# Three waits between two stages: the fc2 bias, the padding's last piece and the first fetch

## The diff under test

The scaling of fc2's bias moves ahead of GpSimd's last send. The tail of the rows is no longer written by GpSimd in two pieces behind the sends, but by SyncE in one, behind its four padding writes, counted by `s_padw`. The first fetch waits for nine padding writes and no longer for `s_add`, so not for the tail of `out`; GpSimd's first add still waits for that.

```diff
-        ADD0 = 64
+        ADD0 = 32
...
             write_padding(eng, range(0, E1, 2))
+            eng.dma_start(rows[E1 * REGION:E1 * REGION + SLOTS, :].rearrange("(s p) d -> p s d", p=P), pad).then_inc(s_padw, 16)
             for u in range(U):
                 eng.wait_ge(s_scat[u], LAST[u] * 2 * T * 16)
                 eng.wait_ge(s_store[u], 16 + LAST[u] * 16)
             eng.wait_ge(s_table, 1)
-            eng.wait_ge(s_padw, 16 * E1)
-            eng.wait_ge(s_add, ADD0)
+            eng.wait_ge(s_padw, 16 * E1 + 16)
...
                 elif name == "send":
 
+                    if i * U + u == B - 1:
+                        eng.wait_ge(s_b2, 16)
+                        eng.tensor_scalar(fc2b, fc2b, SZ, 0.0, ALU.mult, ALU.add).then_inc(s_b2s, 1)
                     eng.wait_ge(s_slot[u], at(i, 1, 1))
...
             run_graphs("gpsimd", step)
 
-            eng.wait_ge(s_b2, 16)
-            eng.tensor_scalar(fc2b, fc2b, SZ, 0.0, ALU.mult, ALU.add).then_inc(s_b2s, 1)
             eng.wait_ge(s_pad, 1)
             for s in range(2):
                 eng.dma_start(out[TOK + s * P:TOK + (s + 1) * P, :], pad[:, s, 0:D]).then_inc(s_add, 16)
-                eng.dma_start(rows[E1 * REGION + s * P:E1 * REGION + (s + 1) * P, :], pad[:, s, :]).then_inc(s_add, 16)
```

## What the kernel has to compute

```python
    def _L1_ffn_ref(x, router_w, router_b, fc1_w, fc1_b, fc2_w, fc2_b):
        ...
        topk_val, topk_idx = jax.lax.top_k(logits, TOP_K)          # TOP_K = 2
        weights = jax.nn.softmax(topk_val, axis=-1)
        ...
        h1, h2 = jnp.split(h, 2, axis=-1)
        a = jax.nn.silu(h1) * h2
        y = jnp.einsum('bteh,edh->bted', a, fc2_w) + fc2_b
        out = jnp.einsum('bted,bte->btd', y, cw)
        return out
    x = x + _L0_gnn_ref(_layernorm(x, axis=-1), adj, ...)
    x = x + _L0_ffn_ref(_layernorm(x, axis=-1), ...)
    x = x + _L1_gnn_ref(_layernorm(x, axis=-1), adj, ...)
    x = x + _L1_ffn_ref(_layernorm(x, axis=-1), ...)
```

## The kernel as it stood

| | |
|---|---|
| time, median of 3 | 1740.18 us |
| profiled execution: its time, its span | 1740.9 us, 1738.6 us |
| TensorE busy in the span | 1568.2 us, 90% |
| VectorE, ScalarE, GpSimd busy | 1302.8, 1007.8, 602.3 us |
| granted TensorE clock, mean | 0.93 of full speed |
| TensorE idle ahead of the first tile's transposes | 24.41 us |

### Its profile

One profiled execution on the slowest core, in us unless ns is written; L12 is line 12 of the kernel. 1 busy time (PEld: TensorE's weight loads), 2 busy tenths in 40 slices (PEclk: granted clock), 3 DMA queues, 4 the chain that ended last, 5 costly groups with the idle time before them and its releaser, 6 DMA issues.

```text
span 1738.6 us, 36444 instructions
## 1 busy us (share of the span) xinstructions
PE 1568.2 (90%) x10576; PEld 1187.8 (68%) x10577; DVE 1302.8 (75%) x4155; ACT 1007.8 (58%) x2144; POOL 602.3 (35%) x645
## 2 busy tenths in 40 slices
PE   5789889989989989989999986399999999999996
PEld 3466566565565565665666654289999999999996
DVE  4689899899899899889888786356666666666664
ACT  3466666667667667667666654155555555555553
POOL 1232353353353353343133122323333333333333
PEclk9889889889889889889989987699999999999998
DMA  5211221221221231222011051424344344443443
GB/s 160 73 55 50 79 92 53 76 94 55 74 93 55 74 95 54 73 80 73 14 62 38 1 207 38 112 47 64 61 68 65 61 64 63 67 66 61 64 68 46
DMA packets 91249, 121.62 MB, mean 70 GB/s; under 512 B 9619, under 2 KB 70163, under 8 KB 91030
## 3 DMA queue, kind: packets, MB, share of 16 engines
q1 hardware_dynamic: 53126, 72.49, 13.8%
q0 software_dynamic: 26848, 36.54, 12.7%
q10 hardware_dynamic: 11184, 11.48, 2.0%
HBM read 67.10 MB, written 53.37 MB: 69 GB/s over the span
## 4 chain that ended last, share of the span: by engine, by line
PE 80%; DVE 15%; ACT 2%; DMA 1%; issue 1%; POOL 1%; SPq 0%; POOLq 0%; DVEq 0%; ACTq 0%
PE bank L916 22%; PE bank L831 12%; PE bank L933 11%; PE bank L855 10%; PE bank L870 4%; PE bank L821 4%; PE bank L813 3%; PE bank L758 3%; DVE top L1140 2%; PE bank L852 2%; DVE top L1156 2%; PE bank L899 2%; DVE xn L1144 2%; PE bank L878 2%; DVE stage L1165 1%
## 5 line engine op out<-in xcount | busy, mean ns | idle before, releaser
L916 PE MATMUL bank<-xt,f1h 128*128 128x256 f16 x2272 | 377.8, 273 | 3.3 <-DVE xt L1316 3.3
L560 POOL DMA_INDIRECT out<-whx,tsel x142 | 221.4, 1559 | 392.3 <-ACT whx L707 314.1
L916 PE MATMUL bank<-xt,late 128*128 128x256 f16 x1136 | 310.5, 273 | 0.0
L1332 DVE SCALAR_TENSOR_TENSOR S<-bank,bsel,S 128x256 f32<-128x256 f32 x284 | 137.3, 483 | 152.6 <-ACT S L693 152.6
L916 PEld LDWEIGHTS bank<-xt,f1h 128*128 x2272 | 222.8, 98 | 30.3 <-issue 4.0
L693 ACT ACTIVATE S<-bank,bsel 128x256 f32<-128x256 f32 x284 | 134.1, 472 | 109.6 <-PE bank L916 109.4
L933 PE MATMUL bank<-f2h,xn 128*128 x1136 | 197.5, 273 | 0.0
L831 PE MATMUL bank<-whx,S 128*128 128x256 f32 x704 | 183.8, 408 | 1.2 <-ACT S L644 0.6
L707 ACT ACTIVATE whx<-whx,gsel 128x256 f32<-128x256 f32 x142 | 64.5, 501 | 167.1 <-DVE whx L1351 167.1
L933 PE MATMUL bank<-late,xn 128*128 x568 | 154.8, 273 | 0.0
L831 PEld LDWEIGHTS bank<-whx,S 128*128 128x128 f32 x704 | 139.0, 207 | 23.1 <-issue 4.1
(11 more groups left out here) (274 smaller groups left out, 3595.5 us busy)
## 6 DMA issues: line engine op xcount, KB each, us to landing
pay<-rows SPq DMA_DIRECT2D x72, 265.0 KB, 2.8
adj<-in_adj SPq DMA_DIRECT2D x16, 1024.0 KB, 7.6
late<-in_f SPq DMA_DIRECT2D x24, 512.0 KB, 4.1
low_d<-late SPq DMA_DIRECT2D x24, 256.0 KB, 4.4
xin<-in_x SPq DMA_DIRECT2D x11, 512.0 KB, 5.3
out<-xr ACTq DMA_DIRECT2D x11, 512.0 KB, 2.9
late<-low_d SPq DMA_DIRECT2D x8, 512.0 KB, 7.4
late<-in_x SPq DMA_DIRECT2D x5, 512.0 KB, 5.3
```

The source lines that it names most:

```text
L560: eng.indirect_dma_start(out, bass.IndirectOffsetOnAxis(tsel[:, q, s:s + 1], 0), ys[q][:, s, :], None, compute_op=ALU.add).then_inc(s_add, 16)
L916: ins = eng.matmul(pmm[c][:, half * SLOTS:(half + 1) * SLOTS], w[:, bass.ds(e, 1), k, f:f + P].rearrange("p e f -> p (e f)"), gxh[v][:, s, ...
L1332: eng.scalar_tensor_tensor(av[c], pmm[c][:, SLOTS:2 * SLOTS], bsel[:, v, HC + c:HC + c + 1], th[c], ALU.add, ALU.mult).then_inc(s_av, 1)
```

## A guess before measuring

The prediction took the first fetch between the stages to set the end, with everything behind it following. Its terms, 4.0 - 0.6 = 3.4 us gained, gave 1736.8 us, with 8 chances in 10 for 1734.8 to 1738.9.

## Timing with the edit

Change in run time: +1.3%.

The kernel after the change takes 1762.44 us (median of 4 runs, 1760.74 to 1763.26), beside 1740.1 us for the kernel before: a ratio of 1.013, 95% interval 1.0118 to 1.0142. It is 22 us slower. The profiled execution took 1763.23 us, its span is 1761.2 us.

What follows compares the result with a forecast made beforehand.

Steps and rivals of the forecast that it cites:

- The rest of stage two moves as one: Stage two, behind the first fetch: an earlier fetch moves the end by as much, with the rest otherwise unchanged.
- The gap between the stages: Between the stages, up to SyncE's first fetch: taking scaling and tail writes off the chain of waits gains 3.4 us.
- 4.0 us of waiting for the tails: SyncE's time from passing the padding wait to passing the tail wait before the first fetch: at most 4.0 us go.
- 0.6 us back for SyncE's extra write: SyncE's fifth padding write lands 0 to 1.2 us behind the old padding wait; 0.6 us is subtracted from the gain.
- The bias: Scaling of fc2's bias, about 1.9 us, fits GpSimd's idle 6.43 us before the first indirect DMA; no new wait.
- The way given for slower: Fifth write queues on SyncE's ring, earlier tail of out slows sends and padding: 5 us against 4.0, 1741.2 us; slower 0.05.

## Afterwards

### Why the prediction was wrong

**The main cause.** The forecast was 1736.8 us, 3.4 us less than before; the kernel took 1762.44 us, 22 us more. The change took `ADD0` from 64 to 32, but VectorE's wait in `add_bias` has its numbers written out (32 * n + 32 on a semaphore that rises by 32 for each tile). With the lower start the same number is reached one tile later, so every tile of stage two waits until the adds of the tile just before have landed, where it used to wait for the tile before last. The kernel before with this wait alone made one tile stricter took 1762.26 us beside 1736.98 us, ratio 1.0138 (1.0122 to 1.0155); the changed kernel took 1762.44 us beside 1740.1 us, ratio 1.013. With the change kept and the meaning of that wait restored it took 1736.56 us beside 1736.98 us, ratio 0.9999 (0.9991 to 1.0008). Both directions point to this wait, and nothing measurable is left to the rest.

**The step that failed: "The rest of stage two moves as one".** The prediction took the loop of 71 tiles to be untouched and reckoned only the gap between the stages. In the diff `ADD0` stands only with the waits that use its name, and the prediction has no term for the one wait on `s_add` that doesn't. The trace of before has a price for it. There the last full tile's work from the start of VectorE's bias (1722.32), through ScalarE's scaling and GpSimd's two issues, to the landing of the second indirect DMA (1726.76 + 3.74) took 8.2 us; with the two small copies ahead of it that is an estimated 8.4 us, more than the 8.30 us in which TensorE does a tile.

**Why a short overrun cost so much.** The work of VectorE, ScalarE and GpSimd and the landing now form a ring: VectorE may copy the next tile's token numbers and add its bias only when the adds of this tile are in `out`. Over the first 69 steps from tile to tile the kernel before took 572.5 us, 8.30 us each, and the changed one 596.3 us. Of these 23.8 us more, 65 ordinary steps make about 13 us: they took 8.50 us on average, 0.20 us longer than TensorE's work. The other four make about 11 us: they took 10.7 to 11.3 us, and in each GpSimd had paused for 2.7 to 3.1 us between its two indirect DMAs. The kernel before had four such pauses too (2.5 to 3.1 us), and its tiles kept their 8.30 us, since the adds had a tile of slack. The end behind these steps is 0.9 us longer (17.8 against 16.9 us), and the first step began 2.1 us earlier, since the send between the stages had begun 1.8 us earlier: 23.8 + 0.9 - 2.1 = 22.6 us, the difference of the spans.

The stretches of 24 us behind one such pause (GpSimd's two issues stood 4.57 us apart before and 4.23 us apart after, instead of 1.86) show what the slack did. The kernel before, then the kernel after; columns: stretch, length, PE, PEld, DVE, ACT and POOL busy, granted clock, DMA share, GB/s:

```profile
1264.00:1288.00 24.00, 24.00 (x222) 21.65 (x221) 14.91 (x44) 12.34 (x32) 10.50 (x7) 1.00 0.41 63
```

```profile
1276.00:1300.00 24.00, 21.79 (x185) 18.79 (x183) 13.59 (x42) 12.31 (x32) 8.54 (x6) 0.93 0.39 62
```

Before, TensorE stayed busy for all 24 us. After, it was busy for 21.79 us, and its granted clock was 0.93 of full speed on average, so part of the stretch was at the lower level (1.2 GHz); the engine had idled in it, as it had not before.

The Trainium skill, "DMA: Bandwidth & Descriptors", section "Anatomy of one DMA — SWDGE (gpsimd) path", gives a DMA issued by GpSimd a fixed cost of about 2.0 us, most of it the confirmation that the last byte has landed; with its rate the 131 KB of one add come to an estimated 2.3 us. An add in this case's trace took 3.73 us from the start of its issue, which is 1.4 us more; the trace agrees only if the 1.55 us of issue is counted apart: 3.73 - 1.55 = 2.2 us.

**The gap between the stages: right in kind, too large.** The prediction took 4.0 us of waiting for the tails away and gave 0.6 us back for SyncE's extra write, 3.4 us in sum. With the meaning of VectorE's wait restored the change was worth 0.4 us by the medians, and by its interval at most 1.6 us. (That this run's 1736.56 us lies next to the forecast of 1736.8 us is luck: the kernel before took 3 us less in that series too.) The mis-sized term is the 4.0 us. It is the time from the padding's landing to the tails' landing, but the fetch also waits for the send, and that landed in between. The send's last indirect DMA in the kernel before:

```profile
L543 POOL DMA_INDIRECT rows<-pay,slot x1: 956/956/956, 1115.8 to 1115.8; - x1
...
DMA to landing us min/median/max: 7.3/7.3/7.3
```

It landed at 1115.8 + 7.3 = 1123.1, 2.2 us ahead of the last tail (1125.3). In another execution of the same code between the stages the send landed 1.3 us ahead of it (1121.9 and 1123.2). So only 1.3 to 2.2 us could be had by taking the tails away. The send itself did not move: counted from its first indirect DMA, its last one landed after 16.1 and 16.7 us with the code of before and after 16.3 us in two kernels with the tails off the chain. In the one profile of the changed kernel it took 18.3 us, with the same bytes, so a single execution can't settle less than 2 us here. The extra padding write was not what held the fetch in any of these profiles, though in the changed kernel's it landed only 0.2 us ahead of the send. More bytes do cost time: another 265 KB of padding, waited for like the rest, made the kernel 1.8 us slower on average (0.7 to 2.8 us).

**The bias: right.** It ran in GpSimd's idle time in 1.90 us, and GpSimd's idle time ahead of its next instruction fell from 6.43 to 4.45 us, with the same releaser. It also bought nothing that can be measured: with the scaling put back behind the sends the kernel took 1736.71 us beside 1736.56 us, and the fetch was issued 16.99 us after the send's first indirect DMA beside 17.09 us.

**The way given for slower was not the one that came.** The prediction gave slower 0.05 and named only a queue on SyncE's ring that would end at 1741.2 us. A changed start of a counted semaphore is a way of its own for slower, and it reaches as far as the semaphore's last wait.

### What to carry to other kernels

When a diff changes where a counted semaphore starts, list every wait on that semaphore, those with literals above all, and say for each which event it now means; here the wait that became stricter by one tile left the results right and showed only in the time. Then compare the ring that it closes, with the landing of the DMA in it, with the time of one tile on the busiest engine, and ask what slack the wait of before had given to irregular pauses. And before a wait is priced by its length, find the landing that comes last among all the others that the same step waits for: only the distance to that one can be won.

### What the runs showed of the hardware

The last indirect DMA of the send, issued behind the padding's traffic, landed 6.8 to 9.0 us after its issue in the six executions, and the send's first one, issued ahead of that traffic, after 2.6 to 2.8 us. The second add of each tile in stage two landed after 3.8 us (median). In the changed kernel's profile the 16 DMA engines were busy 0.85 of the stretch from 1102 to 1117 us.

GpSimd had four pauses of its own between the two indirect DMAs of a pair, in the kernel before, in the changed one and in the kernel before with the stricter wait. They come every 15 tiles, so once in 30 of these DMAs: 2.68 us of idle time put down to "issue" at 1274.13 us after, 3.02 us at 1264.86 us before. In the kernels that wrote the tail of `out` in four pieces and that of the rows by SyncE no pause fell between the two DMAs of a pair. What makes them was not tried.
